# Planning tables built inside the first rows stage, index copies first in ScalarE's queue, and the last stage's weights asked for in another order

### What is the reference?

```python
x = x + gat_two_layers(layernorm(x), src, dst)     # z = x@W; softmax over the edges of a node; weighted sum of z[src]
x = x + ffn_8_experts(layernorm(x))                # top 2 of 8 experts per node, 256 -> 512 -> 256, gelu
x = x + mean_gnn(layernorm(x), src, dst, edge_w)   # weighted mean of x[src], MLP, layer norm
x = x + ffn_global(layernorm(x))                   # logits from the mean over nodes pick 2 experts for all nodes
# gat layer:  e = leaky(el[src] + er[dst]); alpha = softmax_dst(e); out = segment_sum(z[src] * alpha, dst)
# ffn_global: h = gelu(x@W1[e] + b1[e]); y = h@W2[e] + b2[e]; out = layernorm(sum_e w_e*y + x) * gamma + beta
```

### What was edited?

The plan stage goes. Its tiles, semaphores and pieces of instructions become a class, `Plan`, that the rows1 stage creates, and rows1's engines call the pieces: SyncE loads after its weights and stores the small tables before its loop, and stores the segment tables after it; ScalarE clears `agg` by DMA ahead of its first work and waits for it at the end; GpSimd asks for the first two chunks of x, then makes the iotas and zeros, and gathers the edge rows after its loop; VectorE computes the steps ahead of everything and the segment tables (`resets`) after its last chunk. In walks 1 to 3 the first eight index copies stand before ScalarE's waits, and in walks 1 and 2 the node part's weights are asked for ahead of the broadcast of `er`. In ffn the two experts' first matrices and biases have a semaphore of their own, on which TensorE and ScalarE begin; the first down product waits for the scaled matrix, and GpSimd loads its rows without that wait.

```diff
-def plan_steps(nc, io, keep, dram):
-    with Phase(nc, "plan") as ph:
+class Plan:
+    def __init__(self, nc, ph, io, keep, dram):
...
-            dve.wait_ge(loaded, 48)
+            dve.wait_ge(loaded, 32)
...
             dve.drain().then_inc(made, 1)
 
+        def resets(dve):
+            dve.wait_ge(cols_in, 48)
             dve.tensor_copy(keep["dst"][:, :], dsti[:, :])
...
@@ edge_walk, SyncE
             load(0, 0)
+            if node:
+                node.start_sp(sp)
             piece = NA * H // ER_LOADS
             for k in range(ER_LOADS):
                 sp.dma_start(erA[:, k * piece:(k + 1) * piece],
                              er_line[:, k * piece:(k + 1) * piece].to_broadcast([128, piece])).then_inc(er_in, 16)
             load(1, 1)
             if node:
-                node.start_sp(sp)
                 node.load(sp, 0, 0, row_of(sp, 0), None, None)
@@ edge_walk, ScalarE (mean_walk alike, with its w_in wait)
+            for s in range(UNROLL):
+                copy_idx(group(act, s), s)
             act.wait_ge(consts, 1)
             if node:
                 node.start_act(act)
-            for s in range(UNROLL):
-                copy_idx(group(act, s), s)
@@ attention_rows, SyncE
+            plan.load(sp)
+            plan.tables(sp)
             with sp.Fori(0, TURNS) as i:
...
+            plan.store(sp)
@@ attention_rows, GpSimd
+            for k in range(2):
+                pool.dma_start(x[k][:, :, :], chunk_rows(io["x"], k)).then_inc(x_in[k], 16)
+            plan.number(pool)
...
+            plan.zeros(pool)
+            with pool.Fori(0, TURNS - 1) as i:
...
+            plan.gather(pool)
@@ attention_rows, ScalarE
             act.wait_ge(ones_set, 1)
+            plan.clear(act)
             act.wait_ge(w_in, weights_in)
...
             pipeline(act, (std, 1), (tail, 0), (head, 1))
+            plan.cleared(act)
@@ attention_rows, VectorE
+            plan.steps(dve)
             dve.wait_ge(w_in, weights_in)
...
             pipeline(dve, (normed, 1), (split, 0))
+            plan.resets(dve)
@@ batch_ffn
-            for q in range(K):
-                e = sp.value_load(keep["expert"][0:1, q:q + 1], min_val=0, max_val=EXPERTS - 1)
-                one = bass.ds(e, 1)
-                (W1 -> w_in, W2 -> w_in, b1 -> w_in, b2 -> w_in)
+            chosen = [bass.ds(sp.value_load(keep["expert"][0:1, q:q + 1], min_val=0, max_val=EXPERTS - 1), 1) for q in range(K)]
+            for q, one in enumerate(chosen):
+                (W1 -> up_in, b1 -> up_in)
+            for q, one in enumerate(chosen):
+                (W2 -> w_in, b2 -> w_in)
...
-            pool.wait_ge(scaled, 1)
             def load(c, k, used, tiles):
...
                 pool.wait_ge(rows_in[k], used * 32 + 32)
+                pool.wait_ge(scaled, 1)
...
-            act.wait_ge(scaled, 1)
+            act.wait_ge(up_in, 32 * K)
...
-            pe.wait_ge(scaled, 1)
+            pe.wait_ge(up_in, 32 * K)
...
                 if u == 0:
+                    pe.wait_ge(scaled, 1)
                     pe.wait_ge(out_used1, c + 1)
```

More of the change, by code:

```diff
@@ L100, in make_identity @@
                        pattern=[[-1, 128]], channel_multiplier=1).then_inc(sem, 1)
-def plan_steps(nc, io, keep, dram):
-    with Phase(nc, "plan") as ph:
+class Plan:
+    def __init__(self, nc, ph, io, keep, dram):
         per = GROUP_TILES
         half = STEP_TAB // 2
[L110 to L138, removed]
-        checked = NODE_TILES - LEAD
[L140 to L147, removed]
-        loaded, cols_in, rows_in, iotas, made, stored, tabs, nils, agg_clear = (
[L149 to L154, removed]
@@ new lines, in __init__ @@
+        dst = ph.sb("p_dst", [half, 2, per, TILE + 2], I32)
+        reset = ph.sb("p_reset", [half, 2, per, TILE + 1])
+        rr = ph.sb("p_rr", [half, 2, 2, 2, per])
+        dsti = ph.sb("p_dsti", [128, TILES], I32)
+        first = ph.sb("p_first", [128, GROUPS], I32)
+        last = ph.sb("p_last", [128, GROUPS], I32)
+        firstf = ph.sb("p_firstf", [128, GROUPS])
+        span = ph.sb("p_span", [128, GROUPS], I32)
+        windows = ph.sb("p_windows", [128, GROUPS])
+        ones = ph.sb("p_ones", [128, GROUPS])
@@ new lines, in __init__ @@
+        ends = ph.sb("p_ends", [128, GROUPS])
+        starts = ph.sb("p_starts", [128, GROUPS])
+        pick = ph.sb("p_pick", [128, GROUPS])
+        gidx = ph.sb("p_gidx", [128, GROUPS])
+        gidxi = ph.sb("p_gidxi", [128, GROUPS], I32)
+        stepi = ph.sb("p_stepi", [128, 2], I32)
+        step = ph.sb("p_step", [128, 2])
+        g1 = ph.sb("p_g1", [128, 2])
+        fg = ph.sb("p_fg", [128, 2])
+        sg = ph.sb("p_sg", [128, 2])
+        n0 = ph.sb("p_n0", [128, 2])
+        n0i = ph.sb("p_n0i", [128, 2], I32)
@@ new lines, in __init__ @@
+        gi = ph.sb("p_gi", [128, 2], I32)
+        nit = ph.sb("p_nit", [1, 1])
+        niti = ph.sb("p_niti", [1, 2], I32)
+        lane = ph.sb("p_lane", [128, 1], I32)
+        lanef = ph.sb("p_lanef", [128, 1])
+        winx = ph.sb("p_winx", [128, WIN], I32)
+        nil = ph.sb("p_nil", [128, 10 * AGG_W])
+        checked = NODE_TILES - LEAD
+        due = ph.sb("p_due", [1, checked], I32)
+        duef = ph.sb("p_duef", [1, checked])
+        late = ph.sb("p_late", [1, checked])
+        tail = ph.sb("p_tail", [1, 2])
@@ new lines, in __init__ @@
+        unit = ph.sb("p_unit", [1, MAX_UNITS], I32)
+        unitf, lead = ph.sb("p_unitf", [1, MAX_UNITS]), ph.sb("p_lead", [1, MAX_UNITS])
+        tailf, begin = ph.sb("p_tailf", [1, MAX_UNITS]), ph.sb("p_begin", [1, 1])
+        spare, spares = ph.sb("p_spare", [1, MAX_UNITS // 2, 2], I32), ph.sb("p_spares", [1, MAX_UNITS])
+        loaded, cols_in, rows_in, iotas, made, stored, tabs, nils, agg_clear = (
+            ph.sem("p_" + n) for n in ("loaded", "cols_in", "rows_in", "iotas", "made", "stored", "tabs", "nils", "agg_clear"))
@@ L155, in _, with load @@
+        idsem = ph.sem("p_idsem")
+        def load(sp):
             sp.dma_start(first[:, :], io["first_dst"].to_broadcast([128, GROUPS])).then_inc(loaded, 16)
             sp.dma_start(last[:, :], io["last_dst"].to_broadcast([128, GROUPS])).then_inc(loaded, 16)
-            sp.dma_start(dsti[:, :], io["dst_cols"]).then_inc(loaded, 16)
+            sp.dma_start(dsti[:, :], io["dst_cols"]).then_inc(cols_in, 16)
             sp.dma_start(keep["src"][:, :], io["src_cols"]).then_inc(cols_in, 16)
@@ L159, in _, with tables @@
             sp.dma_start(keep["ew"][:, :], io["ew_cols"]).then_inc(cols_in, 16)
+        def tables(sp):
             sp.wait_ge(made, 1)
@@ L167, in _, with store @@
             sp.dma_start(keep["minus_n0B"][:, :], dram["n0f"].to_broadcast([128, STEP_TAB])).then_inc(tabs, 16)
+        def store(sp):
             sp.wait_ge(made, 2)
@@ L174, in _, with clear @@
             sp.wait_ge(stored, 112)
-            sp.wait_ge(cols_in, 32)
-        @block.scalar
-        def _(act):
+            sp.wait_ge(cols_in, 48)
+        pieces = [(r, min(r + 1280, NODE_ROWS)) for r in range(0, NODE_ROWS, 1280)]
+        CLEARS = len(pieces) + 2
+        def clear(act):
             act.wait_ge(nils, 1)
-            pieces = [(r, min(r + 1280, NODE_ROWS)) for r in range(0, NODE_ROWS, 1280)]
             for lo, hi in pieces:
@@ L185, in _, with cleared, number @@
                 act.dma_start(t[NP:NODE_ROWS, :].rearrange("(p r) w -> p (r w)", p=128), nil[:, 0:LEAD * w]).then_inc(agg_clear, 16)
[L186 to L190, removed]
+        def cleared(act):
+            act.wait_ge(agg_clear, CLEARS * 16)
+        def number(pool):
             make_identity(nc, pool, keep["ident"], idsem)
@@ L199, in _, with zeros, gather @@
             pool.drain().then_inc(iotas, 1)
+        def zeros(pool):
+            pool.memset(nil[:, :], 0.0).then_inc(nils, 1)
+        def gather(pool):
             pool.wait_ge(made, 1)
@@ L205, in _, with steps @@
                     in_offset=bass.IndirectOffsetOnAxis(ap=gi[0:half, c:c + 1], axis=0)).then_inc(rows_in, 16)
-        @block.vector
-        def _(dve):
+        def steps(dve):
             dve.wait_ge(iotas, 1)
@@ L277, in _ @@
             dve.drain().then_inc(made, 1)
+        def resets(dve):
+            dve.wait_ge(cols_in, 48)
             dve.tensor_copy(keep["dst"][:, :], dsti[:, :])
-            dve.wait_ge(cols_in, 32)
             dve.tensor_scalar(keep["ew"][:, :], keep["ew"][:, :], 0.0, None, ALU.max)
@@ L332, in _ @@
             dve.drain()
+        self.load, self.tables, self.store, self.clear, self.cleared = load, tables, store, clear, cleared
+        self.number, self.zeros, self.gather, self.steps, self.resets = number, zeros, gather, steps, resets
 class SecondRows:
@@ L1219, in attention_rows @@
         sems = {n: ph.sem(n) for n in names.split()}
+        plan = Plan(nc, ph, io, keep, dram)
         w_in, augmented, var_ready, std_ready, h_used2, tr_ready = (sems[n] for n in (
@@ L1245, in _ @@
                     sp.sem_inc(stored2, 1)
```

(33 more changed lines are left out.)

### What did one profiled run look like?

How to read it: one execution, slowest core, us unless ns; L and a number is a source line. 1 busy time by engine, 2 the same in 40 slices (tenths; PEclk the granted TensorE clock), 3 DMA queues, 4 the chain that set the end, 5 groups by cost and what they waited for, 6 DMA issues and landing times. The chain is left out here.

```text
span 4478.2 us, 61845 instructions
## 1 busy us (share of the span) xinstructions
PE 2880.4 (64%) x11722; PEld 1813.1 (40%) x11722; DVE 2066.6 (46%) x6161; ACT 1638.0 (37%) x4965; POOL 2626.9 (59%) x2692
## 2 busy tenths in 40 slices
PE   2336666666644666676664899805767666673999
PEld 2223333333322333333333788702434344342666
DVE  4266776776725565565656112172232332323222
ACT  1223333333323444444440233203455554542233
POOL 1177777777717777777760455416777777770221
PEclk9767777787766777777776999957888888885999
DMA  5557677677724555555540666595555555552111
GB/s 161 149 115 130 120 121 129 121 121 124 125 73 128 136 140 137 141 136 140 136 122 23 203 218 222 185 275 135 144 149 143 148 144 148 145 143 61 49 56 55
DMA packets 365122, 599.14 MB, mean 134 GB/s; under 512 B 85628, under 2 KB 257706, under 8 KB 363658
## 3 DMA queue, kind: packets, MB, share of 16 engines
q0 software_dynamic: 132640, 374.21, 37.5%
q1 hardware_dynamic: 196106, 184.44, 13.7%
q10 hardware_dynamic: 36160, 38.56, 2.7%
HBM read 487.65 MB, written 109.30 MB: 133 GB/s over the span
## 5 line engine op out<-in xcount | busy, mean ns | idle before, releaser
L804 POOL DMA_INDIRECT walk_rows<-z_two_heads,walk_idx x784 | 786.7, 1003 | 297.3 <-issue 228.3
L804 POOL DMA_INDIRECT walk_rows<-z_one_head,walk_idx x784 | 762.3, 972 | 331.2 <-issue 230.8
L1929 POOL DMA_INDIRECT walk_rows<-h,walk_idx x784 | 746.5, 952 | 269.1 <-issue 236.3
L2074 PE MATMUL walk_ps_part<-walk_rows,walk_whot 128*80 128x257 f32 x1568 | 510.9, 465 | 321.8 <-DMA walk_rows<-h,walk_idx 257.8
L944 PE MATMUL walk_ps_part<-walk_rows,walk_whot 128*80 128x257 f32 x1568 | 540.4, 479 | 0.0
L944 PE MATMUL walk_ps_part<-walk_rows,walk_hot 128*80 128x258 f32 x1568 | 505.7, 453 | 0.0
L907 PE MATMUL walk_ps_row_scores<-keep_ident,walk_rows 128*32 128x128 f32 (+1 forms) x98 | 34.6, 353 | 711.6 <-DMA walk_rows<-z_two_heads,walk_idx 359.1
L2074 PEld LDWEIGHTS walk_ps_part<-walk_rows,walk_whot 128*80 128x80 f32 x1568 | 263.2, 183 | 500.4 <-issue 464.0
L944 PEld LDWEIGHTS walk_ps_part<-walk_rows,walk_whot 128*80 128x80 f32 x1568 | 261.8, 186 | 134.9 <-issue 96.2
L907 PEld LDWEIGHTS walk_ps_row_scores<-keep_ident,walk_rows 128*32 128x32 f32 (+1 forms) x98 | 9.8, 100 | 749.4 <-issue 748.8
L944 PEld LDWEIGHTS walk_ps_part<-walk_rows,walk_hot 128*80 128x80 f32 x1568 | 249.4, 175 | 113.1 <-issue 56.6
(11 more groups left out here) (376 smaller groups left out, 5146.0 us busy)
## 6 DMA issues: line engine op xcount, KB each, us to landing
exp_w<-in_ffn_W SPq DMA_DIRECT2D x108, 512.0 KB
agg<-walk_window ACTq DMA_DIRECT2D x198, 80.3 KB
walk_n_agg<-agg SPq DMA_DIRECT2D x104, 128.5 KB, 2.6
x<-walk_n_x SPq DMA_DIRECT2D x104, 128.0 KB, 3.2
h<-walk_n_h SPq DMA_DIRECT2D x104, 128.0 KB, 2.7
walk_rows<-z_two_heads,walk_idx POOLq DMA_INDIRECT x784, 3.4
walk_rows<-z_one_head,walk_idx POOLq DMA_INDIRECT x784, 3.1
comb_ya<-y_tokens POOLq DMA_DIRECT2D x28, 448.0 KB, 8.2
```

The source lines that it names most:

```text
L804: pool.indirect_dma_start(out=Z[k // 2][:, k % 2 * GROUP_TILES + t, :], out_offset=None, in_=table, in_offset=bass.IndirectOffsetOnAxis(ap ...
L1929: pool.indirect_dma_start(out=Z[k // 2][:, k % 2 * GROUP_TILES + t, :], out_offset=None, in_=table, in_offset=bass.IndirectOffsetOnAxis(ap ...
L2074: last = pe.matmul(P[k % 2][0:WIN, 0:HW], S[k % HOTS][:, t, :], Z[k // 2][:, k % 2 * GROUP_TILES + t, :], start=t == 0, stop=t == GROUP_TI ...
```

### How long did it take before?

| | |
|---|---|
| Median of 3 runs | 4471.54 us |
| The profiled execution | 4479.85 us, span 4478.2 us |
| Busy: PE, DVE, ACT, POOL | 64%, 46%, 37%, 59% of the span |
| plan | from 0, until rows1 begins |
| rows1 | first instruction at 53.23 us, last of VectorE at 171.57 us (0.17 us long) |
| walk1 | first instruction at 182.90 us |
| walk2 | first instruction at 1324.52 us, first gather at 1327.65 us |
| walk3 | first instruction at 3033.58 us |
| ffn | first weight DMA issued at 4114.25 us, first down product on TensorE at 4134.73 us |

### What was predicted before the run?

All four changed places lie on the path: barriers separate stages and GpSimd's gathers pace the walks. 30 + 20 + 6.5 + 3.5 = 60 us, rounded down to 58, gave 4414 us, 4396 to 4436 us in 8 of 10 cases.

### Did it help?

The edit saved 1.3% of the run time.

The kernel after takes 4414.89 us (median of 4 runs, 4408.99 to 4420.1), the one before 4474.66 us in the same comparison; the ratio is 0.9866, with a 95% interval of 0.9847 to 0.9885. The forecast was 4414 us. In a second comparison on another occasion the same kernel took 4405.04 us and the ratio was 0.9841 (0.9826 to 0.9855). By the medians the gain is 60 to 74 us, and the kernel's own scatter between occasions is some 10 us.

A forecast was written before the change was run, and what follows sets the result against it.

The forecast's parts named there:

- The head of the rows stage: Start of rows1: first layer norm near 18 us instead of 64.72 us, 47 us less.
- The loop: In rows1: clearing agg shares the DMA with the first chunks, about 3 us given back.
- The tail: End of rows1: segment tables and stores move walk1's start from 11 to about 25 us after VectorE's last chunk, 14 us lost.
- The first walk: walk1: index copies first bring the first gather 22 us earlier, trimmed to 20 us for sharing the DMA.
- The second walk: walk2: 1.5 us gained, from 3.1 us between start and first gather.
- the third walk: walk3: 5 us gained, from 7.3 us between start and first gather.
- the last stage: ffn: up products run while the second matrix is loaded and scaled; 3.5 us counted of 6.5 us.
- The feared slowing: Clears and gathers stretch rows1 by 35 us, walk1 gains nothing: 4485 us; slower by over 0.2% had chance 0.02.

### Why was the prediction right, and where two of its terms were not?

The kernel went from 4474.66 to 4414.89 us, and 4414 us had been forecast. The main cause is the one named: work that stood before the first useful instruction of a stage now runs beside something else. With only the plan merged into the first rows stage the kernel took 4437.19 us (0.9913 of the kernel before), with only the walks' index copies and weights moved 4447.85 us (0.9938), with only the last stage's change 4474.95 us (0.9992, not distinct from 1). Some of the forecast's terms were off, though, and that they nearly cancelled was luck.

**The head of the rows stage: mis-sized.** The forecast had the first layer norm at 18 us instead of 64.72 us, since VectorE's table steps had ended at 14.7 us. It came at 26.1 us. Two waits had not been counted, and both are GpSimd's. It now issues two loads of x ahead of the iotas (the rows of running numbers that VectorE waits for), and the drain behind them ends only at 10.9 us although the last iota ends at 5.0 us: the second load landed at 10.73 us. And it clears a large buffer while VectorE computes, which holds one 0.2 us scalar operation for 2.9 us. With the loads behind the iotas and the clearing first, the layer norm started at 18.07 us, as forecast, and the first walk 8 us earlier. The Trainium skill, SBUF — State Buffer, calls the port pair that VectorE and GpSimd share an exclusive lock, held for the whole instruction while the other blocks; the trace agrees in the ends, the operation ends within 0.1 us of the memset's end (14.80 and 14.71 us), and it took 0.22 us once the memset had been moved. It does not show which of the two took the ports first: VectorE's row begins at 11.91 us, the memset's at 12.44 us. The price of the drain could have been foreseen: in the kernel before, GpSimd drained behind a small store of its own, which landed 5.4 us after its issue, and was idle for 5.9 us before the first load of x.

**The loop: near, but not shown.** 3 us were counted for the clearing of agg beside the first chunks. The loop from the first layer norm to the last split took 107.6 us on average before (four executions, 103.9 to 112.0) and 110.6 us with the plan merged (ten, 107.6 to 114.0); the two profiled executions compared by stages had 106.8 and 114.0 us, 4.2 us more than counted. The clearing itself was not taken away in any run, so that it is the cause of the 3 us is not shown.

**The tail: right.** 14 us were given back, from 11 to 25 us between VectorE's last chunk and the start of the first walk, as forecast: the tables need 9.8 us of VectorE, and from their first store's issue to the walk's start it is 15 us. The 11 us were one execution's; four with the old rows stage had 7.0 to 11.8 us. Making the tables in VectorE's idle time gained 1 us, as SyncE waited for the last chunk's store to land before it issued the tables'. With that order changed too, and the head mended, the tail was 21.2 us.

**The first walk: a right mechanism, and a gain besides.** 22 us had been worked out for the first gather and trimmed to 20 us for sharing the DMA with the broadcast. The first gather moved by 22.3 us, and with only the reordering the walk took 1123.8 us against 1143.8 us on average in three executions with the old order: 20.0 us, the trimmed number. Where the plan was merged, the reordering was worth 15.6 us (1125.9 us in the one execution without it, 1110.3 us on average in nine with it). What takes the 2 us and more is not separated. The rest of the walk's 26 us belongs to the plan's merge, which the forecast gave nothing here: in all four executions with the old rows stage the gathers took 1027 to 1035 us from first to last, in all ten with the merged one 1014 to 1028 us, on average 11 us less. In the four, VectorE stopped nine times for 6 to 10 us after the branch at the end of its loop, and every wait of GpSimd's for indices (3 to 11 us in all) came some 10 us after such a stop; in the ten there was no such stop and no such wait. Why the stops went with the merge is open.

**The second walk, the third walk, and the last stage: right where it can be told.** The stages gave 1.9, 4.4 and 4.3 us against 1.5, 5 and 3.5 us. The first gather moved by 1.4 us in the second walk and 4.9 us in the third, which bears the mechanism out; the second walk's own length scattered by 13 us between four executions with the old rows stage (1072.3 to 1085.6 us), so the match of its 1.9 us is chance. In the last stage the first up product starts at 4068.11 us and the down product at 4074.85 us, directly behind 6.5 us of up products, so the second matrix's scaling is hidden. The weights' new place in the walks, ahead of the broadcast, brought nothing that shows: with it undone alone 4413.69 us, against 4414.89 and 4405.04 us.

**The untouched experts stage.** Most of the 5.5 us by which it looks shorter are scatter: the kernel before, run again, took 509.5 us there instead of 513.3 us.

The forecast's sum of 60 us thus holds by luck: 12.6 us too many in the rows stage met 6 us of the first walk and 5.5 us of scatter. The stage table, not the total, tests such a forecast. The feared slowing, clears and gathers that stretch the rows stage by 35 us, did not show: its DMA share rose only in the first slices (84% from 26 to 54 us of the kernel after, against 39% in the same 28 us of the loop before).

### What carries over to other kernels?

A stage that ends in a barrier is priced at both ends: what moves into it must find idle time on its engine and also on the queue that stores its results, since one wait for a landing ahead of those stores can take nearly the whole gain back (1 us was left of 8 here). Before a GpSimd DMA is put first, look who waits for a drain behind it. Where a pacing engine runs almost without a gap, what its first instruction waits for is worth nearly its full length: 20.0 of 22.3 us here, for eight small copies moved above a wait. And an engine that does not pace can still cost: look for its longest idle times that nothing in the trace explains, and at what waits for it some microseconds later.

### What did the runs show that was not expected?

- GpSimd's drain behind two loads that it had issued itself released VectorE 5.9 us after its last operation (10.90 against 5.00 us), and with 2.3 us of other work put between them only 4.2 us after it (11.37 against 7.18 us). Without a load ahead of it, it took 0.1 us. The second load had landed at 10.73 us, and in the kernel before a drain behind a small store ended at 59.48 us, the store having landed at 59.40 us: the drain ends with the landing.
- The first walk, paced by GpSimd's gathers, was about 11 us shorter whenever the plan was part of the rows stage, though no instruction of it differs. VectorE's nine stops of 6 to 10 us after its loop's branch were there in all four executions with the old stage and in none of the ten others.
- Between 69 and 92 of the walk's 784 gathers took over 1.1 us instead of 0.95 us, and this alone differs by 18 us between executions. Nearly all of them (1092 of 1097) end 0.8 us after the end of one 0.82 us product of VectorE's, in whose first 0.5 us they began; so their number depends on how the two engines fall in step. The Trainium skill, SBUF — State Buffer, has GpSimd write the descriptors of its DMAs through the port pair that it shares with VectorE; that these ports make the long ones was not tested here, as no run moved the product.
